# Two-layer graph kernel: order of the first loads, place of one test, and the last scales by Ln and Exp

### What is the reference?

```python
h = jnp.maximum(_layernorm(x, axis=-1), 0.0)           # x is 2048x128, adj 2048x2048 of 0 and 1
x1 = swish((adj @ h) @ W0 + b0)
x  = x + swish((adj @ x1) @ W0 + b0)
h = jnp.maximum(_layernorm(x, axis=-1), 0.0)
XW = h @ W1
s_col, s_row = XW @ a[0, :f], XW @ a[0, f:]
den = exp(leaky_relu(s_row[:, None] + s_col[None, :], 0.01))
num = adj @ den
att = where(num != 0, den / where(num != 0, num, 1.0), 0.0)
x = x + adj @ (att @ XW)
```

### Which lines change?

Unit 0 of adjT is issued ahead of GpSimd's memsets, and the wait for x between units 0 and 1 is dropped. x comes over two queues, SyncE's (chunks 0, 2) and ScalarE's (1, 3), and the constants are shared out between them. The score weights (`W1T`, `a1`) are multiplied later and copied out of another bank. Thirteen instead of fourteen tests come before `second_low(2)`. The scales of the last 512 nodes are exp(-0.5 ln(v + eps)) on ScalarE instead of a square root there and a reciprocal on VectorE, so that the table of Ln and Exp is loaded before the squares. The offsets' matmul follows 2 instead of 3 tiles of plain sums, and the row selection follows 6 instead of 9.

```diff
--- before.py
+++ after.py
@@ -347,8 +347,10 @@
 
         @block.sync
         def _(sp):
-            for c in range(C):
+            for c in (0, 2):
                 sp.dma_start(x_sb[:, part(c)], x_d[:, part(c)]).then_inc(s_x[c], 16)
+            for dst, src in ((b.w0_sb, W0), (b.b0c_sb, b0c)):
+                sp.dma_start(dst, src).then_inc(s_ld, 16)
             sp.wait_ge(s_unit[3], 16)
             for dst, src in ((b.w1_sb, W1), (plan_sb, plan), (b.upper_sb, upper)):
                 sp.dma_start(dst, src).then_inc(s_later, 16)
@@ -371,6 +373,7 @@
                 c, a = divmod(u, Q)
                 pool.dma_start(at_r[:, c, part(a)], at_d[u]).then_inc(s_unit[u], 16)
 
+            load(0)
             pool.memset(b.eps_sb, EPS).then_inc(s_const, 1)
             pool.memset(b.ones_sb, 1.0).then_inc(s_const, 1)
             pool.memset(b.tiny_sb, 1e-15).then_inc(s_const, 1)
@@ -378,8 +381,6 @@
             pool.wait_ge(s_const, 4)
             pool.affine_select(out=ident, in_=ident, compare_op=ALU.not_equal, fill=1.0, base=0,
                                pattern=[[-1, P]], channel_multiplier=1).then_inc(s_const, 1)
-            load(0)
-            pool.wait_ge(s_x[0], 16)
             for u in range(1, T):
                 load(u)
             pool.dma_start(d_hi[ROWS:P, :], pattern[ROWS:P, 0:NS]).then_inc(s_pat, 16)
@@ -532,18 +533,18 @@
             first_low(2)
             first_norm(3)
             first_low(3)
-            dve.wait_ge(s_wa, 1)
-            dve.tensor_copy(score_w, bank(7)[:, 0:2]).then_inc(s_wac, 1)
             for u in range(4):
                 test(u)
             second_low(0)
             for u in range(4, 9):
                 test(u)
+            dve.wait_ge(s_wa, 1)
+            dve.tensor_copy(score_w, bank(3)[:, 0:2]).then_inc(s_wac, 1)
             second_low(1)
-            for u in range(9, 14):
+            for u in range(9, 13):
                 test(u)
             second_low(2)
-            for u in range(14, 16):
+            for u in range(13, 16):
                 test(u)
             second_low(3)
             dve.wait_ge(s_later, 3 * 16)
@@ -590,8 +591,7 @@
             for g in (3, 4):
                 dve.wait_ge(s_back, g + 1)
                 dve.tensor_scalar(ht_sb[C - 1][:, within(g)], back_bank(g)[:, within(g)], 0.0, None, ALU.max).then_inc(s_ht, 1)
-            dve.wait_ge(s_std, C + 4)
-            chain.step(dve.reciprocal(rstd[:, part(C - 1)], std[:, part(C - 1)]))
+            dve.wait_ge(s_std, C + 5)
             take_scores(3)
             take_scores(4)
 
@@ -824,7 +824,9 @@
                 act.wait_ge(s_ub, row_order.index(c) + 1)
                 act.activation(chunk(ub_sb, c), bank(row_bank[c]), ACT.Copy, scale=1.0 - SLOPE).then_inc(s_ubc, 1)
 
-            for dst, src in ((b.w0_sb, W0), (b.b0_sb, b0), (b.b0c_sb, b0c), (b.war_sb, W1T), (b.a_sb, a1)):
+            for c in (1, 3):
+                act.dma_start(x_sb[:, part(c)], x_d[:, part(c)]).then_inc(s_x[c], 16)
+            for dst, src in ((b.war_sb, W1T), (b.a_sb, a1), (b.b0_sb, b0)):
                 act.dma_start(dst, src).then_inc(s_ld, 16)
             act.preload_act_table_set("sqrt_and_others")
             act.wait_ge(s_const, 5)
@@ -854,12 +856,13 @@
             turned(2)
             second_swish(3)
             second_swish(4)
-            act.preload_act_table_set("sqrt_and_others")
+            act.preload_act_table_set("natural_log_exp_and_others")
             square(3)
             square(4)
             act.wait_ge(s_spread, 2)
-            act.activation(std[:, part(C - 1)], spread_sums, ACT.Sqrt, bias=b.eps_sb[:, 0:1], scale=1.0 / F).then_inc(s_std, 1)
-            act.preload_act_table_set("natural_log_exp_and_others")
+            act.activation(std[:, part(C - 1)], spread_sums, ACT.Ln, bias=b.eps_sb[:, 0:1], scale=1.0 / F).then_inc(s_std, 1)
+            act.wait_ge(s_std, C + 4)
+            act.activation(rstd[:, part(C - 1)], std[:, part(C - 1)], ACT.Exp, scale=-0.5).then_inc(s_std, 1)
             act.wait_ge(s_rcc, G)
             act.activation(eg_sb[:, :, 0], row, ACT.Exp).then_inc(s_e, 1)
             act.activation(eg_sb[:, :, 1], row, ACT.Exp, scale=SLOPE).then_inc(s_e, 1)
@@ -953,9 +956,7 @@
 
             def second_dense(c):
                 pe.wait_ge(s_act1, c + 1)
-                if c == 0:
-                    pe.wait_ge(s_wac, 1)
-                else:
+                if c > 0:
                     pe.wait_ge(s_lo1, c)
                 for i in range(Q):
                     mm = pe.matmul(bank(7)[:, i * F:(i + 1) * F], x1t_sb[:, i * P:(i + 1) * P], b.w0_sb,
@@ -966,6 +967,8 @@
 
                 pe.wait_ge(s_lo1, a + 1)
                 pe.wait_ge(s_unit[c * Q + a], 16)
+                if (a, c) == (0, 3):
+                    pe.wait_ge(s_wac, 1)
                 for t in tiles(a):
                     if (a, c) == (C - 1, C - 1) and t == T - 2:
                         score(2)
@@ -1064,14 +1067,13 @@
                 mm.then_inc(s_oxp, 1)
 
             first(0)
-            first(1)
-            pe.wait_ge(s_ld, 5 * 16)
-            pe.matmul(bank(7)[:, 0:2], b.war_sb, b.a_sb, start=True, stop=True).then_inc(s_wa, 1)
-            for u in (2, 3, 4):
+            for u in (1, 2, 3, 4):
                 first(u)
             first_dense(0)
             first(5)
             second_dense(0)
+            pe.wait_ge(s_ld, 5 * 16)
+            pe.matmul(bank(3)[:, 0:2], b.war_sb, b.a_sb, start=True, stop=True).then_inc(s_wa, 1)
             first(6)
             second(0, 0)
             first(7)
@@ -1131,15 +1133,15 @@
             broadcast_rows(2)
             pe.wait_ge(s_sq, 1)
             pe.wait_ge(s_pq3, 1)
-            plain(range(3))
+            plain(range(2))
             pe.wait_ge(s_count, 1)
             pe.matmul(offsets, b.upper_sb, counts, start=True, stop=True).then_inc(s_off, 1)
-            plain(range(3, 9))
+            plain(range(2, 6))
             pe.wait_ge(s_key, 2)
             pe.wait_ge(s_hot, 1)
             pe.matmul(gotr, hot_sb[:, NS:NS + ROWS], pay_sb[:, 1].rearrange("p v t -> p (v t)"),
                       start=True, stop=True).then_inc(s_got, 1)
-            plain(range(9, T)).then_inc(s_pqd, 1)
+            plain(range(6, T)).then_inc(s_pqd, 1)
             pe.wait_ge(s_key, 4)
             pe.wait_ge(s_hot, 2)
             pe.wait_ge(s_resr, 1)
```

### Where does the old version spend its time?

The page is one execution under the profiler, slowest core; times in us unless marked ns, Lnnn a source line. Parts: engine busy times, 40 slices in busy tenths (PEclk is TensorE's granted clock), DMA queues, the critical chain, the costliest instruction groups (busy, mean ns, idle before and its releaser), DMA issues.

```text
span 162.7 us, 2281 instructions
## 1 busy us (share of the span) xinstructions
PE 143.8 (88%) x829; PEld 113.1 (69%) x829; DVE 90.8 (56%) x235; ACT 60.7 (37%) x116; POOL 33.0 (20%) x60
## 2 busy tenths in 40 slices
PE   0039999999999999999999889799989999999990
PEld 0027878877786688888977436565778889888870
DVE  0786799999999930490533476980577141100331
ACT  2467522021220211533746722797588262000000
POOL 4795000000000303303003166795000000000000
PEclk9999999999999999999999999999999999999999
DMA  4999999999983300000122041303000000000033
GB/s 115 325 423 423 421 414 405 416 419 415 421 325 110 153 0 0 4 2 0 56 77 64 0 129 23 94 0 84 20 0 0 4 0 0 0 0 0 2 135 132
DMA packets 7488, 22.83 MB, mean 140 GB/s; under 512 B 1051, under 2 KB 3772, under 8 KB 5298
## 3 DMA queue, kind: packets, MB, share of 16 engines
q0 software_dynamic: 3040, 17.94, 29.4%
q1 hardware_dynamic: 3856, 4.58, 9.3%
q10 hardware_dynamic: 578, 0.13, 0.5%
HBM read 20.69 MB, written 2.10 MB: 140 GB/s over the span
## 4 chain that ended last, share of the span: by engine, by line
PE 57%; DVE 28%; ACT 6%; issue 3%; DMA 2%; POOL 1%; DVEq 0%; ACTq 0%; POOLq 0%
DVE odd L514 20%; PE psB L1216 9%; PE psB L1217 9%; PE psA L973 8%; PE psA L974 8%; PE psB L1201 3%; PE psA L1201 3%; PE psB L1056 3%; DMA x_sb<-x 2%; PE psB L1163 2%; ACT h_sb L767 2%; PE psB L1032 2%; DVE lo L489 2%; PE psA L1177 1%; ACT hi L772 1%
## 5 line engine op out<-in xcount | busy, mean ns | idle before, releaser
L942 PE MATMUL psB<-at_r,hi 128*128 128x512 f32 x64 | 28.4, 444 | 11.0 <-DMA at_r<-adjT 11.0
L514 DVE SCALAR_TENSOR_TENSOR odd<-at_r 128x2048 bf16<-128x2048 f32 x16 | 36.6, 2290 | 1.3
L973 PE MATMUL psA<-at_r,hi 128*128 128x512 f32 x64 | 26.2, 410 | 0.6 <-DVE lo L504 0.6
L943 PE MATMUL psB<-at_r,lo 128*128 128x512 f32 x64 | 26.5, 414 | 0.0
L1216 PE MATMUL psB<-at_r,y_hi 128*128 128x512 f32 x64 | 25.2, 394 | 0.0
L974 PE MATMUL psA<-at_r,lo 128*128 128x512 f32 x64 | 25.1, 392 | 0.0
L1217 PE MATMUL psB<-at_r,y_lo 128*128 128x512 f32 x64 | 25.0, 390 | 0.0
L942 PEld LDWEIGHTS psB<-at_r,hi 128*128 128x128 f32 x64 | 13.0, 204 | 14.9 <-DMA at_r<-adjT 12.1
L943 PEld LDWEIGHTS psB<-at_r,lo 128*128 128x128 f32 x64 | 13.0, 204 | 3.2 <-issue 0.6
L973 PEld LDWEIGHTS psA<-at_r,hi 128*128 128x128 f32 x64 | 12.0, 188 | 3.5 <-DVE lo L504 1.0
L974 PEld LDWEIGHTS psA<-at_r,lo 128*128 128x128 f32 x64 | 12.1, 188 | 2.4 <-issue 0.2
(11 more groups left out here) (202 smaller groups left out, 210.8 us busy)
## 6 DMA issues: line engine op xcount, KB each, us to landing
at_r<-adjT POOLq DMA_DIRECT2D x16, 1024.0 KB, 22.3
x_sb<-x SPq DMA_DIRECT2D x4, 256.0 KB, 4.7
rt_sb<-xT SPq DMA_DIRECT2D x1, 1024.0 KB, 4.9
outT<-rt_sb SPq DMA_DIRECT2D x4, 256.0 KB, 2.6
rows<-xw_all SPq DMA_DIRECT2D x3, 256.0 KB, 2.3
rows<-xw_all SPq DMA_DIRECT2D x2, 128.0 KB, 1.8
pattern_r<-pattern POOLq DMA_DIRECT2D x1, 256.0 KB, 3.0
plan_sb<-plan SPq DMA_DIRECT2D x1, 246.5 KB, 9.9
```

What stands on the lines that cost most here:

```text
L514: dve.scalar_tensor_tensor(odd, tile, 0.5, tile, ALU.is_gt, ALU.not_equal, accum_out=b.odd_sb[:, u:u + 1]).then_inc(s_odd, 1)
L942: pe.matmul(bank(4 + c % 2), hi0[:, t, :], rhs, start=(t == 0), stop=False)
L943: mm = pe.matmul(bank(4 + c % 2), lo0[:, t, :], rhs, start=False, stop=(t == T - 1))
L973: pe.matmul(bank(c), hi1[:, t, :], rhs, start=(t == 0), stop=False)
```

### How long did it take before?

| what | value |
|---|---|
| time, three runs | 164.91 us median (164.22 to 165.0) |
| profiled execution | 164.63 us, span 162.7 us |
| PE busy | 143.8 us (88%), 829 matmuls |
| DVE busy | 90.8 us (56%), of it 36.6 us in the 16 tests (L514) |
| ACT, POOL busy | 60.7 us, 33.0 us |
| POOL's wait for x in the midst of the adjT issues (L372) | 2.3 us |
| DMA | 405 to 425 GB/s in slices 3 to 11 of 40 (about 8 to 45 us) |
| TensorE clock granted | full in every slice |

### What was predicted before the run?

While adjT arrives, TensorE's matmuls and then VectorE's test chain were taken to bind in turn. A front gain of 1.6 us plus 0.4 us in the tail made 2.0 us off 164.91, so 162.9 us, range 161.8 to 164.3.

### Faster or slower?

Run time stayed within half a per cent, down by 0.49%.

| | before | after |
|---|---|---|
| median | 164.74 us (20 runs) | 163.87 us (20 runs) |
| ratio | | 0.9951, interval 0.9931 to 0.9972 |
| profiled execution's span | 162.7 us | 162.1 us |

The changed kernel is 0.5% faster: some 0.8 us, where 2.0 was forecast. The median lies inside the stated range of 161.8 to 164.3 us, near its slow end, and the gain is less than half of the forecast one. Some executions of most kernels here, with a mean granted clock of 0.99 or less, take about 1 us longer, and how many of them a set holds moves its median.

The account below looks back on a forecast made before the run.

Parts of the forecast that it names:

- The front was to bring 1.6 of the 2.0 us: Up to the tail: fourth low piece near 58.8 us, where TensorE had wanted it near 60.4; about 1.6 us survive.
- TensorE begins near 9.6 us and is at the third unit near 16: While adjT arrives: TensorE starts near 9.6 us instead of 10.96, third unit's products near 16 instead of 17.54.
- the 0.4 us allowed for x: At the start: allowance of 0.4 us for x arriving later beside unit 0 of adjT.
- It then stops only for the fourth low piece, near 18.4 us, and the waits for later units go: Early adjT stream: a stop at 18.4 us, 1.0 us gained; short later waits, such as 0.24 us at 23.55, should go.
- The moved test frees TensorE of the third low piece: Layer two: with one test moved behind it, the third low piece ends near 51 us instead of 53.06.
- The fourth low piece limits the front to 1.6 us: Layer two: the test chain is no shorter, so this piece comes near 58.8 us and about 1.6 us survive.
- The tail is worth 0.4 us: Tail: exponentials 0.7 us sooner, offsets about 0.8 us earlier; 0.4 us counted, since plain sums must finish before block selection.
- faster by over 0.5%: Whole kernel: the outcome of a gain above 0.5%, given chance 0.84.
- within 0.5%: Whole kernel: the outcome of a change of at most 0.5% either way, given chance 0.11.
- the strongest rival named: Start: adjT's packets crowd out x, normalisations and tests start 2.5 us later, about 165.8 us; slower by over 0.5% had 0.05.

### Why was the prediction wrong?

**The main cause of the measured outcome.** The gain of 0.5% is for the most part the tail's, and that comes from the table load that left the chain: the two exponentials follow the scores at once (91.35 us) instead of behind a 1.28 us table load (92.18). With the new tail alone the kernel took 164.03 us against 164.66 (ratio 0.9959), and with the new loads and tests alone 164.76 against 164.66 (0.9994). The front was to bring 1.6 of the 2.0 us and brought nothing that the intervals show, perhaps 0.3 us (164.24 against 164.55 among the executions with a granted clock above 0.99). Most of its gain was taken back on the way, when the small packets of two columns of constants came into the full stream of adjT. With these packed into a wider transfer, the changed kernel took 162.7 us against 164.61 (0.9888, interval 0.9856 to 0.9921).

**TensorE begins near 9.6 us and is at the third unit near 16: close, and in part by luck.** It began at 10.05 and was there at 15.74. The first statistics of x started at 4.72 us, against 4.70, so the 0.4 us allowed for x was not needed; it was unit 0, landing near 10.0, that held TensorE. This late start was made good by a slow first stretch of 4.0 us instead of 5.7, which the forecast did not have and nothing in the change explains.

**It then stops only for the fourth low piece, near 18.4 us, and the waits for later units go: the step that failed.** The first stop came at 18.16, where unit 3 and the low piece were ready within 0.1 us of each other; the stops for units 4 and 5, and for later ones at 35.43 and 40.41, were not foreseen. I took it for granted that units issued 1.9 us sooner land that much sooner, and looked at what TensorE's operands allow. Units land when the stream has brought them. Between 2 and 4 us the DMA engines were 81% busy before and 83% after, so there was little idle time to fill: what was won is the lead of 4 to 6 us (376 GB/s against 291).

Then the change's own reordering took it back. Between 10 and 12.5 us there were 211 packets under 512 bytes instead of 41, and 0.73 MB came instead of 1.07, which at 429 GB/s is 0.8 us of stream. The last unit landed near 50.5 us, against 50.2 before, though issued 1.9 us sooner. The waits of TensorE's weight loads for units after the first grew from 1.1 to 4.4 us, and its matmuls stood for 1.4 us instead of not at all. It came to the product behind the third low piece at 53.23 us, against 53.12. With the columns left out altogether it came there at 51.74, and with them packed into a wider transfer at 52.27.

Some of this is the place of one late unit, which the changed kernel waited for at 35.43, the packed one at 39.46 and the one without columns not at all; the two medians, 1.0 us apart by their ratios, do not hang on one trace.

Nor was the fourth low piece the only one to stop TensorE once the stream was in time: with packed columns it also stood at 27.96 us for the first low piece of layer two, which VectorE makes behind four tests. The product behind that piece could therefore start only 0.56 us sooner than before (28.52).

The Trainium skill, on the page "DMA: Bandwidth & Descriptors", section "Queues, rings and completion order", says that each DMA engine takes turns between its queues and drains a whole packet from one before it switches. If the packets that the profile counts are those, one of 4 bytes takes a turn as one of 8 KB does, which is an inference. The trace agrees in kind: in the dip both constant queues held such packets, and the busy share was 0.96 at 292 GB/s. It does not show what was lost at each turn: the packets of these two queues took only 3.8 and 3.2% of the DMA engines' time there, while the share of adjT's queue fell from 107.7 to 88.6%.

**The moved test frees TensorE of the third low piece: right, but idle.** That piece was ready at 50.57 us, as reckoned near 51; TensorE had no use for it before 53.23. With packed columns and the old tests the wait for it was 0.73 us and the kernel the same as before (164.87 against 164.61, ratio 1.0002). All three together, early issue, moved test and packed columns, brought the centring from 86.14 to 85.17 us, 0.97 us of front in the trace. Packed columns with the moved test but the old issue order, and with the new order but the old tests, were not run, so how the 0.97 us divide between issue and test is not shown.

**The fourth low piece limits the front to 1.6 us: not reached.** With the columns left out the centring started 1.56 us sooner than before, near to that limit, and yet VectorE had stood idle for 0.48 us before it made that piece, at 57.97, waiting for ScalarE. The piece did not hold TensorE in any trace; the limit was not tried.

**The tail is worth 0.4 us: the sum held, its parts did not.** The trace has 0.45. Ln and Exp alone, with the plain sums in their old groups, shortened the stretch from the centring to the block selection by 0.78 us, and the kernel took 163.69 us against 164.66. The regrouping, counted as a help since offsets come sooner, took 0.30 back in the trace (the medians point the same way, but their intervals overlap): TensorE reaches the offsets and the row selection too soon and stands, and all 64 plain sums must be done before the block selection anyway. The Trainium skill, on the page "ScalarE: Activation LUTs", section "Table sets: the hidden batching unit", counts one load for ln and exp together, since one set has both; the trace agrees, with no load between the Ln at 90.55 us and the Exp at 90.85 and 91.35.

**What it teaches about reading.** The sign was forecast, but the size fell just short of "faster by over 0.5%", which had been given 0.84, into "within 0.5%", which had 0.11. The part of the forecast that held, the tail, was the small one, and the strongest rival named was the stream crowding x. It was the constants that crowded the stream.

### What carries over to other kernels?

Before an earlier issue is counted as an earlier landing, look at the busy share of the DMA engines in the window that it should fill, and at every transfer that the change pushes into the busy stretch: count its packets, not its bytes. A column of constants was best brought here as part of a wider row. A wait that is the last by little, like the 0.62 us here, hides a whole change to what ends just before it, so such changes must be tried together.

### What did the runs show of the hardware that was not expected?

- 1.5 KB in 256 packets of 4 and 8 bytes cost the stream 0.6 to 0.9 us when they fell in its full stretch (unit 5 at 22.92 us with the front alone and 23.23 with the whole change, against 22.34 when packed), and 0.1 us when most of them came between 5 and 10 us (23.55 against 23.42).
- TensorE's slow first stretch differs in length from trace to trace, with the granted clock shown as full in all: matmuls were 0.43 us apart from 10.96 to 16.67 us before, from 10.05 to 14.06 after, and from 10.89 to 14.45 in the kernel before with packed columns, which began no sooner than before. What sets the length was not tried.
- Units of adjT mostly land 2.5 us apart, but in each trace one or two of units 8 to 12 come 2.8 to 3.5 us behind the one ahead, and not the same ones (the waits at 35.43 us after and at 39.46 with packed columns are two of them). The stream's rate in the windows does not show it; what makes it was not tried.
